# Reordering TensorE's work in the first stage of a two-layer kernel, with added products of zeros

**Profiler page.** One profiled execution on the slowest core, in us unless ns is written; L12 is line 12 of the kernel. 1 busy time (PEld: TensorE's weight loads), 2 busy tenths in 40 slices (PEclk: granted clock), 3 DMA queues, 4 the chain that ended last, 5 costly groups with the idle time before them and its releaser, 6 DMA issues.

```text
span 438.5 us, 4421 instructions
## 1 busy us (share of the span) xinstructions
PE 411.7 (94%) x1507; PEld 214.1 (49%) x1507; DVE 329.5 (75%) x673; ACT 194.5 (44%) x321; POOL 34.4 (8%) x48
## 2 busy tenths in 40 slices
PE   7887898889999999999999999999999999999994
PEld 3344376577956384354544533334544433443362
DVE  4899989978764995979988798697635862374475
ACT  3355659543156413546154455253055626334432
POOL 1222424111000000000000000000000000000002
PEclk9898899989999999999999999999999999999998
DMA  7300000130000000000000000000000000000001
GB/s 243 128 1 1 1 0 1 17 140 1 0 1 0 2 0 0 0 1 1 1 1 0 0 1 24 1 0 1 0 0 1 25 1 0 1 0 0 1 0 48
DMA packets 4886, 7.10 MB, mean 16 GB/s; under 512 B 1031, under 2 KB 3713, under 8 KB 4737
## 3 DMA queue, kind: packets, MB, share of 16 engines
q1 hardware_dynamic: 4031, 4.92, 3.3%
q10 hardware_dynamic: 834, 1.91, 1.2%
HBM read 5.78 MB, written 1.05 MB: 16 GB/s over the span
## 4 chain that ended last, share of the span: by engine, by line
PE 70%; DVE 20%; ACT 4%; issue 2%; POOL 1%; DMA 1%; SPq 0%; POOLq 0%; DVEq 0%; ACTq 0%
PE ring L1379 22%; PE ring L1359 7%; PE bankA L198 5%; PE ring L1374 4%; PE ring L1361 3%; PE ring L1387 2%; DVE e2v L961 2%; PE ring L1401 2%; PE ring L1394 2%; PE ring L1405 2%; PE timebank L300 2%; PE bankA L300 2%; PE specbank L275 2%; PE bankA L275 2%; PE ring L1398 2%
## 5 line engine op out<-in xcount | busy, mean ns | idle before, releaser
L1379 PE MATMUL ring<-hm,wc 128*128 128x512 f32 (+1 forms) x252 | 108.6, 580 | 0.0
L1379 PEld LDWEIGHTS ring<-hm,wc 128*128 128x128 f32 x252 | 46.1, 190 | 61.0 <-issue 52.1
L1588 DVE SCALAR_TENSOR_TENSOR hm<-xtm,cst,h 128x512 f32<-128x512 bf16 x48 | 33.2, 745 | 2.8 <-ACT h L1493 2.8
L198 PE MATMUL bankA<-wconv,h2w 128*128 128x256 f32 x128 | 32.5, 401 | 0.0
L1507 ACT ACTIVATE gts<-ring 128x512 f32<-128x512 f32 (+1 forms) x18 | 9.9, 550 | 49.0 <-PE ring L1379 49.0
L1493 ACT ACTIVATE h<-ring,vec 128x512 f32<-128x512 f32 x32 | 21.8, 687 | 18.2 <-PE ring L1361 15.7
L198 PEld LDWEIGHTS bankA<-wconv,h2w 128*128 128x128 f32 x128 | 24.3, 199 | 4.8 <-issue 1.9
L1374 PE MATMUL ring<-hm,wc 64*128 64x512 f32 (+1 forms) x84 | 22.9, 621 | 1.2 <-DVE hm L1588 1.2
L1677 DVE SCALAR_TENSOR_TENSOR f2e<-hl,f2e 128x512 f32<-128x512 f32 (+1 forms) x9 | 5.7, 631 | 24.0 <-ACT hl L1538 23.9
L1359 PE MATMUL ring<-zs,wc 128*128 128x512 f32 x40 | 20.8, 602 | 0.8 <-DVE zs L1679 0.8
L1504 ACT ACT_TABLE_LOAD x8 | 10.3, 1283 | 25.3 <-PE ring L1379 25.3
(11 more groups left out here) (280 smaller groups left out, 813.1 us busy)
## 6 DMA issues: line engine op xcount, KB each, us to landing
wc<-in_w_c SPq DMA_DIRECT2D x1, 1664.0 KB
out<-xall SPq DMA_DIRECT2D x8, 128.0 KB, 1.9
cst<-in_const ACTq DMA_DIRECT2D x1, 838.5 KB, 8.9
wc<-in_x_feat SPq DMA_DIRECT2D x1, 768.0 KB, 9.8
wc<-in_k_time ACTq DMA_DIRECT2D x1, 512.0 KB
bconv<-in_bcast SPq DMA_DIRECT2D x1, 512.0 KB, 10.5
wc<-in_x_feat ACTq DMA_DIRECT2D x1, 256.0 KB, 4.1
wa<-in_w_a SPq DMA_DIRECT2D x1, 256.0 KB, 4.0
```

The costliest lines, as they stand in the source:

```text
L198: ins = pe.matmul(at, h2w[:, n, u % 2, u // 2:u // 2 + P], wconv[:, tap, :], start=False, stop=(h == HALVES - 1 and tap == TAPS - 1))
L1379: ins = pe.matmul(dst[:, at], wc[:, w:w + P], hm[:, seat(j, made + g - 1), at], start=False, stop=(g == PAIRS - 1))
L1588: dve.scalar_tensor_tensor(hm[:, seat(j, k), :], picked, cst[:, C_EG + g:C_EG + g + 1], h[:, g, :], ALU.is_equal, ALU.mult).then_inc(S["hm ...
```

**Old kernel.**

| what | before |
|---|---|
| median of 3 runs | 438.01 us |
| profiled execution: its time, its span | 440.64 us, 438.5 us |
| TensorE matmul, busy | 411.7 us (94%) |
| VectorE, busy | 329.5 us (75%) |
| ScalarE, busy | 194.5 us (44%) |
| mean granted TensorE clock | 0.98 |
| granted clock in 33 to 41, 46 to 54 and 86 to 94 us | 0.79 each |
| granted clock in 54 to 86 and 94 to 160 us | 1.00 |

**Task.**

```python
# layer 0, mixer: three products, a recurrence over the tokens, one product
k = k_in @ Wk;  v = v_in @ Wv;  r = sigmoid(r_in @ Wr)
x = layernorm(x + (r * wkv(time_decay, time_first, k, v)) @ Wo)
# layer 0, feed-forward: x and its weights rounded to fp8, one product ("linear" below)
x = layernorm(x + fp8_gemm(x))
# layer 1, mixer: product, 4-tap convolution and silu, long convolution by Fourier transform, gate, product
xz = W_in x;  x1, z = split(xz)
x1 = silu(conv4(x1) + conv_b)
y = irfft(rfft(x1) * rfft(k_ssm)) + x1 * D_skip
x = layernorm(x + W_out (y * silu(z)))
# layer 1, feed-forward: two rounds of 2 of 8 experts and a shared expert, then a halting gate
...
```

**Change tried.** Five things are changed. In turn 2 the value product of chunk 3 is issued before `turn2` instead of behind it, and the receptance product stays behind it; ScalarE places the window of chunk 0 before the output exponentials of chunk 2 instead of behind them. In turn 4 the half of `forward_half(1, 0)` that writes the first bank is issued before the first `piece` instead of at the turn's end, with a lead of 2 on the products that it may run ahead of; the other half stays at the end. Products of zeros of 512 columns are issued at three places, on banks that are free then: four before `turn1` in turn 1, three before `lin` in turn 1, three before the window of chunk 1 in turn 3. The nine products of zeros at the start are written by the new function `zeros`.

```diff
--- before.py
+++ after.py
@@ -262,10 +262,10 @@
 
             return sum(BATCH for n in FOLDED if n < c) + b + 1
 
-        def forward_half(pe, c, b, bank, ahead=0):
+        def forward_half(pe, c, b, bank, ahead=0, evens=range(2)):
 
             after(pe, prod_done, 2 * c + b - ahead)
-            for e in range(2):
+            for e in evens:
                 for ri in range(2):
                     at = bank[:, e, ri * INNER:(ri + 1) * INNER]
                     if c in FOLDED:
@@ -273,7 +273,8 @@
                         continue
                     for par in range(2):
                         ins = pe.matmul(at, block_of(C_FWD, par, e, ri), xtm[:, c, b * HALVES + par, :], start=(par == 0), stop=(par == 1))
-            ins.then_inc(fwd_done, 1)
+            if 1 in evens:
+                ins.then_inc(fwd_done, 1)
 
         def keep_odd(act, c, b, bank):
 
@@ -673,11 +674,11 @@
                     if c > 0 and valid(c):
                         if c < CHUNKS - 1:
                             state_exps(c)
-                        else:
+                        if valid(c - 2):
                             window(c - 2)
                         output_exps(c)
                         copy_key(c + 1)
-                    if valid(c - 2) and c != CHUNKS - 1:
+                    if valid(c - 2) and c >= CHUNKS:
                         window(c - 2)
                     if valid(c - 1):
                         act.wait_ge(rstd1, c)
@@ -711,6 +712,10 @@
             def piece(pe, c, n, h=0):
                 if valid(c):
                     if h == 0:
+                        if n == 0 and c == 1:
+                            after(pe, piece_kept, c * PIECES - 1)
+                            for k in range(3):
+                                pe.matmul(piecebank[0][:, :], warm[:, 0:P], warm[:, :], start=True, stop=True)
                         if n == 0:
                             pe.wait_ge(window_placed, c + 1)
                             pe.wait_ge(bias_split, 1)
@@ -726,6 +731,10 @@
                             ins.then_inc(piece_done, 1)
 
             def first_pe(pe):
+                def zeros(pe, dst, count):
+                    for n in range(count):
+                        pe.matmul(dst[:, :], warm[:, 0:P], warm[:, :], start=True, stop=True)
+
                 def project_key(c):
 
                     if c == 1:
@@ -741,10 +750,10 @@
                     pe.matmul(psk[:, :], wmix[:, 0, 0, :], cur(hT, c), start=True, stop=False)
                     pe.matmul(psk[:, :], wmix[:, 1, 0, :], prev(hT, c), start=False, stop=True).then_inc(k_done, 1)
 
-                def project_value(c):
+                def project_value(c, kinds=((1, psv, v_done), (2, psr, r_done))):
 
                     after(pe, r_copied, c)
-                    for q, dst, done in ((1, psv, v_done), (2, psr, r_done)):
+                    for q, dst, done in kinds:
                         if c == 0:
                             pe.wait_ge(weights_mixed, 2 * q + 2)
                         pe.matmul(dst[:, :], wmix[:, 0, q, :], cur(hT, c), start=True, stop=False)
@@ -803,16 +812,25 @@
                             pe.wait_ge(r_copied, CHUNKS)
                             pe.wait_ge(piece_kept, BATCH)
                             forward_half(pe, 0, 0, pskv)
+                        if c == CHUNKS - 2:
+                            project_value(c + 1, ((1, psv, v_done),))
                         turn2(c - 2)
                         if c == CHUNKS - 2:
-                            project_value(c + 1)
+                            project_value(c + 1, ((2, psr, r_done),))
+                        if c == CHUNKS:
+                            pe.wait_ge(piece_kept, PIECES + BATCH)
+                            forward_half(pe, 1, 0, psro, 2, (0,))
                         piece(pe, c - 2, 0, 0)
+                        if c == 1:
+                            pe.wait_ge(spec_kept, 2)
+                            zeros(pe, piecebank[0], 4)
                         turn1(c - 1)
                         piece(pe, c - 2, 0, 1)
                         if c < CHUNKS:
                             piece(pe, c - 2, 1, 0)
                             if c == 1:
                                 taps_spectra(pe, c)
+                                zeros(pe, psf, 3)
                             lin(c - 1)
                         else:
                             forward_half(pe, 0, 1, pskv)
@@ -822,7 +840,7 @@
                         piece(pe, c - 2, 2)
                         piece(pe, c - 2, 3)
                         if c == CHUNKS:
-                            forward_half(pe, 1, 0, psro, 1)
+                            forward_half(pe, 1, 0, psro, 1, (1,))
                     else:
                         inverse_half(pe, 0, 0, psf)
                         turn2(c - 2)
@@ -838,8 +856,7 @@
                         taps_spectra(pe, c)
 
                 pe.wait_ge(warm_set, 1)
-                for n in range(9):
-                    pe.matmul(psv[:, :], warm[:, 0:P], warm[:, :], start=True, stop=True)
+                zeros(pe, psv, 9)
                 pe.wait_ge(first_in, 16)
                 pe.wait_ge(columns_set, 1)
                 project_key(0)
```

**After the run.** Run time stayed within half a per cent, down by 0.42%.

| | before | after |
|---|---|---|
| median | 437.93 us (13 executions, 437.77 to 440.87) | 436.44 us (13 executions, 436.24 to 437.60) |
| ratio after to before | | 0.9958, 95% interval 0.9939 to 0.9977 |
| fastest execution | 437.77 us | 436.24 us |
| profiled execution: time, span | 440.64 us, 438.5 us | 437.18 us, 435.0 us |
| mean granted clock of the profiled execution | 0.98 | 0.998 |

The medians differ by 1.5 us (0.34%). The two profiled executions differ by 3.5 us, and that difference is not the change alone: the one of before took 2.7 us more than before's own median.

The account below looks back on a forecast made before the run. Layer 0 was taken as a chain of VectorE, ScalarE and TensorE, with TensorE nearly gapless from 89 us. From 438.0 us, 3.1 + 1.0 = 4.1 us, reduced a little for a clock falling elsewhere, gave 434.3 us, range 432.2 to 437.2.

Parts of the forecast that it names:

- The term of the moved half unit: Turn 4: half the forward unit, 1.81 us, moved into TensorE's 1.40 us wait, shortens the turn's end, less 0.41 us overshoot.
- The term of the clock: Turn 4, behind the wait: if the clock holds, the first eight convolution products save 3.59 - 1.89 = 1.70 us.
- The term of turn 2: Turn 2: value product fills a 1.54 us wait; TensorE some 3 us earlier, but VectorE's slack lets at most 1.0 us count.
- the forecast's 3.1 us for turn 4: Turn 4's whole saving: 1.81 us off its end, less 0.41 us overshoot, plus 1.70 us from the clock.
- The zeros: Turns 1 and 3: turn 1's speed the tap transforms but give nothing by themselves; turn 3's wait has no clock fall behind.
- The way to a slower kernel: Longer TensorE waits before turns 1 and 2's linear products and in turn 4; three clock falls, 1.70 us each: 439.0 us; slower 0.07.

**Why the prediction was right in direction and too large in its gain.**

**The outcome and its main cause.** The kernel went from 437.93 to 436.44 us; the forecast was 434.3 us, 432.2 to 437.2. The gain of the median comes from one part: eight products of a forward unit moved into a wait of 1.40 us before the convolution of turn 4. With that part alone the fastest execution took 436.51 us; with everything but that part the fastest took 437.89 us, no less than the unchanged kernel (437.7 us). The profiles show it inside turn 4: from the start of its transposes to the start of the inverse transform TensorE takes 18.64 us in all three profiles with the moved half (after the change from 85.94 to 104.58 us), and 20.11 us in the three profiles without it in which the clock stays up there (in the unchanged kernel from 85.21 to 105.32 us). The difference is 1.47 us, and that of the medians 1.49.

**The term of the moved half unit was right.** The forecast had 1.81 us off the turn's end less 0.41 us of overshoot, 1.4 us. Against a profile of the unchanged kernel in which the clock did not fall, the moved half shortens the end of turn 4 from 3.62 to 1.89 us, 1.73 us. From the transposes to the convolution of turn 4 it takes 3.46 us after the change (85.94 to 89.40) and 3.20 us before it (85.21 to 88.41), so the overshoot is 0.26 us, and 1.73 - 0.26 = 1.47 us. That it reaches the end was right too: from the inverse transform to the end of the span it is 435.0 - 104.6 = 330.4 us after and 435.8 - 105.3 = 330.5 us before.

**The term of the clock was the step that failed.** The forecast added 1.70 us because the first eight convolution products of turn 4 took 3.59 us behind the wait, against 1.89 us at full clock. Those durations came from one profiled execution of 440.64 us, while the median was 438.01 us. A second profile of the same unchanged kernel, at 437.91 us, has the same wait of 1.40 us, a granted clock of 1.00 from 86 to 94 us instead of 0.79, and 1.99 us for the same products. So there was nothing to win back in the executions that set the median. Products of zeros put into that wait, with no work moved, left the fastest executions where they were (437.65 us) and only removed the times above 439 us. Taken off the profiled execution's own 440.64 us, the forecast's whole sum of 4.1 us gives 436.5 us; the forecast took it off the median, which was without most of that excess from the start. Its range holds the measured time because it reached up to a gain of 0.8 us, and not because the sum was right.

**The term of turn 2 failed with it.** The forecast took 1.0 us from a wait of 1.03 us of VectorE before it rounds. That wait was itself made by the low clock: in the second profile of the unchanged kernel VectorE does not wait there. With the value product and the window moved alone, TensorE reached the window 1.9 us earlier and then waited 1.55 instead of 0.52 us for VectorE's rounded values; the ratio was 1.0003. The forecast had the bound right, that VectorE is the tighter chain, and read its slack from the wrong execution.

**The wrong terms are real in the other executions.** The two profiles of the unchanged kernel differ by 2.7 us in span, 1.07 us of it by turn 2 and the rest by the end of turn 4, about the forecast's 1.0 + 1.70 us. In the first of them TensorE took 21.75 us from the transposes of turn 4 to the inverse transform:

```profile
86.34 1.48 PE L757 MATMUL bankA<-cst,xall 128*128 128x128 f32 x4
...
108.09 3.73 PE L300 MATMUL bankA<-cst,abc 128*128 128x128 f32 x32
```

Against the 18.64 us with the moved half that is 3.11 us, the forecast's 3.1 us for turn 4: its price was right for an execution in which the clock falls. Over all comparisons 30 of 73 executions of the unchanged kernel took more than 439.3 us, and 10 of 20 of the two variants that leave the wait of turn 4 empty. Of the 43 executions of the four kernels that fill it (the change with and without its zeros, the split alone, products of zeros alone) none lies more than 1.4 us above the fastest of its kernel. So the change also takes away the times in which the clock falls there. How much of that shows in a median depends on how many of them a comparison draws: three of 13 in the comparison with the change, 10 of 19 in a later one. There the unchanged kernel's median was 439.88 us and that of the change without its zeros 436.61, a gain of 3.27 us: 1.46 us lie between the fastest executions of the two, and the rest comes from the executions above 439.3 us.

**The zeros.** The forecast gave the products of zeros nothing, and without them the changed kernel took 436.25 to 437.36 us, as with them.

**The way to a slower kernel did not come.** The forecast's strongest way to a loss was a clock that falls behind longer waits before the linear products. In turn 2 the wait did grow (1.54 us after the change, 0.52 us in the second profile before it), but the clock did not fall behind it: eight convolution products right after the linear product take 1.95 us, and the granted clock of the profile after is 1.00 from 20 to 125 us.

**What to carry to other kernels.**

Before a term is taken from a profile, hold the profiled execution's own time against the median: here it was 2.6 us above it (440.64 against 438.01 us), and two of the three terms of the sum were that excess. Work moved into a wait pays in every execution; keeping the clock up pays only in those in which it would have fallen, so the two belong in separate terms, the second weighted by how often that is, here 30 of 73. In turn 4 there is little left to move: VectorE now ends 0.2 us before TensorE needs its result, where it had 1.9 us to spare in the second profile before (102.72 + 0.68 = 103.40 against 105.32 us).

**What was not expected of the hardware.**

The clock behind the same idle time is not the same from one execution of a kernel to the next. Behind the wait of 1.40 us the eight products of the unchanged kernel took 3.59 us in one profile, with a mean granted clock of 0.79 from 86 to 94 us, and 1.99 us in the other, with 1.00. With only the value product and the window moved they took 2.84 us behind 1.41 us.

A second spread, of about 0.8 us, goes with the start of the kernel. In the profile after, the first key products run at half speed, and the clock column still says 1.00. The timeline of TensorE and the busy time by stretch there:

```profile
5.77 1.19 PE L746 MATMUL bankA<-wc,wmix 128*128 128x256 f32 x2 [0.57 <-DVE wmix L927]
6.75 1.06 PE L747 MATMUL bankA<-wc,wmix 128*128 128x256 f32 x2
```

```profile
4.00:8.00 4.00, 3.43 (x8) 2.00 (x7) 1.63 (x9) 1.78 (x4) 0.16 (x1) 1.00 0.77 246
```

The same two lines in the second profile of the unchanged kernel:

```profile
5.94 0.67 PE L737 MATMUL bankA<-wc,wmix 128*128 128x256 f32 x2 [0.74 <-DVE wmix L910]
6.45 0.59 PE L738 MATMUL bankA<-wc,wmix 128*128 128x256 f32 x2
```

A pair of 256 columns takes 1.06 us in one and 0.59 us in the other, and VectorE begins to round 0.72 us later in turn 2 of the first. The other profiles fall the same way: it begins there at 57.65 to 57.98 us in the three with the slow start and at 56.89 to 57.16 us in four with the fast one (the fifth, the first profile before, has its wait of 1.03 us there and begins at 58.00). This is the likely reason why the changed kernel's executions stand in two groups, 436.24 to 436.44 and 437.18 to 437.60 us. The profile after is of the second group; none of the first was profiled, but the change without its zeros had the fast start in a profiled execution of 436.64 us. Nine of the ten executions with the split alone lie 0.4 to 1.0 us above their fastest, and the profiled one of these has the slow start as well. Why it came more often there than with the whole change stays open.

The Trainium skill, "TensorE: Matmul & The Clock Gate", section "What's actually happening", says that the throttled clock is the default, that activity releases it, and that the number of slow products at a kernel's start varies from run to run of one kernel. The traces agree as far as they go: the same first products take 1.06 us a pair in the profile after and 0.59 us in that of the unchanged kernel, which does the same work up to there; no two profiles of one kernel show both. The same page, section "Seeing it yourself", warns that the records of the clock's changes are not always reliable. The trace agrees: a clock of 1.00 stands beside products at half speed, so durations are the better witness at the start.
